# A scan of 12 layers over 8 images on one core: the spreading of the B and C rows moved to GpSimd, the first layer read from the input, stores placed by the step table, steps arranged anew

**Profiler page.** The page is one execution under the profiler, slowest core; times in us unless marked ns, Lnnn a source line. Parts: engine busy times, 40 slices in busy tenths (PEclk is TensorE's granted clock), DMA queues, the critical chain, the costliest instruction groups (busy, mean ns, idle before and its releaser), DMA issues. The chain is left out here.

```text
span 18830.1 us, 400222 instructions
## 1 busy us (share of the span) xinstructions
PE 16540.7 (88%) x117033; PEld 9411.3 (50%) x117033; DVE 17188.5 (91%) x16550; ACT 16942.8 (90%) x28657; POOL 16362.5 (87%) x7204
## 2 busy tenths in 40 slices
PE   7888888888888888888888888888888888888886
PEld 4555554555555555555555555555555455555553
DVE  7999999999999999999999999999999999999997
ACT  7999998999999999999999999999999999999995
POOL 7888888888888888888888888888888888888884
PEclk9999999999999999999999999999999999999998
DMA  4444444444444444444444444444444444444443
GB/s 142 135 133 135 134 132 133 131 133 134 135 132 133 136 135 129 135 136 132 135 133 134 133 133 132 135 136 133 135 134 134 135 132 131 135 136 133 133 133 107
DMA packets 1502686, 2507.10 MB, mean 133 GB/s; under 512 B 345552, under 2 KB 345952, under 8 KB 1486688
## 3 DMA queue, kind: packets, MB, share of 16 engines
q1 hardware_dynamic: 1500128, 2477.15, 42.2%
HBM read 2337.97 MB, written 146.99 MB: 132 GB/s over the span
## 5 line engine op out<-in xcount | busy, mean ns | idle before, releaser
L742 POOL TENSOR_TENSOR du<-u,bB 128x1024 f32<-128x1024 f32 x6144 | 14428.9, 2386 | 1049.2 <-DVE hE L818 595.9
L453 PE MATMUL psT<-const,hE 128*128 128x128 f32 x49152 | 7734.7, 288 | 1756.8 <-ACT hT L612 1715.5
L651 ACT ACTIVATE psA<-delta,negA 128x512 f32<-128x512 f32 x12288 | 8591.4, 699 | 754.1 <-DVE hE L818 666.2
L453 PEld LDWEIGHTS psT<-const,hE 128*128 128x128 f32 x49152 | 5466.3, 144 | 5945.8 <-ACT hT L612 4179.1
L818 DVE TENSOR_TENSOR_SCAN hE<-psA,hE,du 128x512 f32<-128x512 f32 x6144 | 7482.3, 1268 | 599.9 <-ACT psA L651 551.5
L612 ACT ACTIVATE hT<-psT 128x512 f32<-128x512 f32 x12288 | 7342.7, 598 | 603.4 <-PE psT L453 545.2
L818 DVE TENSOR_TENSOR_SCAN hE<-psA,du 128x512 f32<-128x512 f32 x6144 | 7131.5, 1206 | 528.3 <-ACT psA L651 513.9
L481 PE MATMUL psY<-hT,pick 128*32 128x256 f32 x49152 | 4215.9, 416 | 147.1 <-issue 77.4
L481 PEld LDWEIGHTS psY<-hT,pick 128*32 128x32 f32 x49152 | 1365.3, 151 | 2435.8 <-issue 1376.5
L569 PE MATMUL psD<-xp,w 128*128 128x512 f32 x3072 | 1659.5, 623 | 1.8 <-ACT xp L690 1.7
L784 POOL TENSOR_TENSOR u<-delta,xf 128x1024 f32<-128x1024 f32 x192 | 456.7, 2379 | 645.7 <-DVE delta L866 645.7
(11 more groups left out here) (111 smaller groups left out, 9550.4 us busy)
## 6 DMA issues: line engine op xcount, KB each, us to landing
bB<-b_rows SPq DMA_DIRECT2D x6144, 256.0 KB, 3.5
pick<-c_rows SPq DMA_DIRECT2D x1536, 256.0 KB, 3.8
w<-w_in SPq DMA_DIRECT2D x96, 1047.0 KB, 4.9
xc<-x_layers SPq DMA_DIRECT2D x192, 512.0 KB, 7.0
x_res<-x_layers SPq DMA_DIRECT2D x192, 512.0 KB, 6.2
x_layers<-x_res SPq DMA_DIRECT2D x192, 512.0 KB, 3.5
b_rows<-rows SPq DMA_DIRECT2D x384, 32.0 KB, 2.8
c_rows<-spread SPq DMA_DIRECT2D x384, 32.0 KB, 3.0
```

Source lines behind the costliest of these rows:

```text
L453: return pe.matmul(out, data, ident, start=start, stop=stop, is_transpose=True, skip_group_check=True)
L651: nc.scalar.activation(psA[:, h, :], delta[:, q % 2, h, :], ACT.Exp, scale=negA[par][:, h, n:n + 1]).then_inc(dA_ready, 1)
L742: nc.gpsimd.tensor_tensor(du[:, s % 4, :, :], u[:, q % 2, :, :], bB[:, ring, :].unsqueeze(1).broadcast_to([P, H2, T]), ALU.mult).then_inc( ...
```

**Starting point.**

| what | before |
|---|---|
| median of 3 runs | 18809.45 us (18808.38 to 18816.83) |
| profiled execution, its own time | 18831.84 us |
| its span | 18830.1 us |
| DVE (VectorE) busy | 17188.5 us (91%) |
| ACT (ScalarE) busy | 16942.8 us (90%) |
| PE (TensorE matmul) busy | 16540.7 us (88%) |
| POOL (GpSimd) busy | 16362.5 us (87%) |
| mean granted TensorE clock | 0.966 of full speed |

**Computes.**

```python
def _block(x, p):                       # x: (8, 1024, 256)
    skip = x
    mu = x.mean(-1, keepdims=True)
    var = ((x - mu) ** 2).mean(-1, keepdims=True)
    xn = (x - mu) / jnp.sqrt(var + LN_EPS) * ln_g + ln_b
    xp = jnp.einsum('bld,ed->ble', xn, pw) + pb
    z = jax.nn.silu(xp)
    xf = jax.nn.softplus(jnp.einsum('bld,ed->ble', xp, cfw) + cfb)
    x1 = _ssm(xf, dbcw, dtpw, dtpb, alog, dp)
    xb = jax.nn.softplus(jnp.einsum('bld,ed->ble', xp[:, ::-1, :], cbw) + cbb)
    x2 = _ssm(xb, dbcw, dtpw, dtpb, alog, dp)[:, ::-1, :]
    return x1 * z + x2 * z + skip

def _ssm(x, dbc_w, dtp_w, dtp_b, A_log, Dp):
    A = -jnp.exp(A_log)                 # 256 x 16
    delta, Bm, Cm = jnp.split(jnp.einsum('bld,ed->ble', x, dbc_w), [32, 48], axis=-1)
    delta = jax.nn.softplus(jnp.einsum('blr,dr->bld', delta, dtp_w) + dtp_b)
    # for each position: h = exp(delta*A)*h + delta*B*x ; y = sum over the 16 states of h*C
    return y + x * Dp
```

**Change tried.** Five things change. The spreading of the B and C rows (`spread`, 32 partitions x 512 elements, four times an item) leaves VectorE for GpSimd, and it reads `rows` in SBUF in place of the PSUM bank; the bank is now given back by ScalarE's copy to `rows`, and `rows` may be written again only after `spread_set`. The copy of the whole input to `x_dram` is dropped except for half an image; layer 0 reads `x_in`. The order of the first DMAs is changed. The stores of `x` and the loads of the residual are issued at steps computed from the table (`new1` at 128 gives 6 and 10 in place of 4 and 8; `new0` at 145 gives 23 and 27 in place of 21 and 25). Most entries of the two tables are moved by one to some steps.

```diff
-      ... "rows0": 43.5, "perm0": 44.5, "rows1": 65.0, "perm1": 66.0, "rows2": 78, "perm2": 79.0,
-      "rows3": 93.5, "perm3": 94.5, "rstd0": 24.0, "norm0": 26, "norm1": 48, "u0": 52, "u1": 74, "u2": 91, "u3": 105,
-      "neg0": 11.0, "neg1": 25, "diag": 68, "gw": 19, "new1": 130, "new0": 145 ...
+      ... "rows0": 43.5, "perm0": 49, "rows1": 64.5, "perm1": 76, "rows2": 78.0, "perm2": 84,
+      "rows3": 94.0, "perm3": 103, "rstd0": 28.0, "norm0": 29, "norm1": 48, "u0": 52, "u1": 74, "u2": 91, "u3": 107,
+      "neg0": 27.0, "neg1": 34, "diag": 60, "gw": 28, "new1": 128, "new0": 145 ...
+STORE = [DO[f"new{c}"] - 2 * STEPS + 6 for c in range(2)]
...
+            def layer_input(j):
+                return x_in if isinstance(j, int) and j < B else x_dram
...
             def store_rows(j, par, q):
-                sp.wait_ge(rows_set, SEGS * j + q + 1)
+                wait_freed(sp, j, par, f"dbc{q}")
                 sp.dma_start(b_rows[par, q], rows[0:N, :]).then_inc(rows_stored, 16)
-                wait_freed(sp, j, par, f"dbc{q}")
+                sp.wait_ge(spread_set, SEGS * j + q + 1)
                 sp.dma_start(c_rows[q]...
...
-                    if s == 4 and not first:
+                    if s == STORE[1] and not first:
                         store_x(i - 1, (b - 1) % B, 1)
-                    if s == 8 and not first:
+                    if s == STORE[1] + 4 and not first:
                         load_res(i - 1, (b - 1) % B, 0)
-                    if s == 21 and not first:
+                    if s == STORE[0] and not first:
                         store_x(i - 1, (b - 1) % B, 0)
-                    if s == 25:
+                    if s == STORE[0] + 4:
                         load_res(i, b, 1)
...
             sp.dma_start(const[:, :], const_in).then_inc(const_loaded, 16)
-            for p in range(2):
-                load_w(0, p)
-            for b in range(B):
-                for h in range(H2):
-                    sp.dma_start(x_dram[b, h], x_in[b, h]).then_inc(x_stored, 16)
-            sp.wait_ge(x_stored, 16 * 2 * B)
             load_xc(0, 0, 0)
+            load_w(0, 0)
             sp.wait_ge(zeros_set, 1)
...
+            load_w(0, 1)
+            sp.dma_start(x_dram[B - 1, :, :, 0, :], x_in[B - 1, :, :, 0, :]).then_inc(x_stored, 16)
             load_xc(0, 0, 1)
...
                     if t == DO[f"rows{q}"]:
                         wait_use(act, j, f"dbc{q}")
                         wait(act, rows_stored, 32 * (SEGS * j + q))
-                        nc.scalar.activation(rows[:, :], psD[bank], ACT.Copy).then_inc(rows_set, 1)
+                        wait(act, spread_set, SEGS * j + q)
+                        nc.scalar.activation(rows[:, :], psD[bank], ACT.Copy).then_inc(psd_free[bank], 1)
...
+                    if t == DO[f"perm{q}"]:                                   # GpSimd
+                        wait_freed(pool, j, par, f"dbc{q}")
+                        wait(pool, rows_stored, 32 * (SEGS * j + q))
+                        nc.gpsimd.tensor_tensor(spread[:, :, :].rearrange("n t b -> n b t"),
+                                                rows[0:2 * N, :].rearrange("n (b t) -> n b t", t=STRIP),
+                                                unit[0:2 * N, :].unsqueeze(2).broadcast_to([2 * N, BLKS, STRIP]),
+                                                ALU.mult).then_inc(spread_set, 1)
...
-                    if t == DO[f"perm{q}"]:                                   # VectorE
-                        wait(dve, rows_set, SEGS * j + q + 1)
-                        wait(dve, rows_stored, 32 * (SEGS * j + q))
-                        dve.tensor_scalar(spread[:, :, :].rearrange("n t b -> n b t"),
-                                          psD[bank][0:2 * N, :].rearrange("n (b t) -> n b t", t=STRIP),
-                                          1.0, None, ALU.mult).then_inc(psd_free[bank], 1)
```

More of the change, by code:

```diff
@@ L55 @@
 W_COLS = W_A + H2 * N
-AT = {"bias0": 15, "bias1": 16, "mean0": 18, "var0": 22, "proj00": 30, "proj01": 32, "conv00": 34, "conv01": 35,
[6 rows of a table removed]
-DO = {"center0": 20, "square0": 21.0, "log0": 23, "rstd0": 24.0, "norm0": 26, "center1": 42.0, "square1": 43,
[11 rows of a table removed]
+AT = {"bias0": 13, "bias1": 14, "mean0": 18, "var0": 22, "proj00": 30, "proj01": 32, "conv00": 35, "conv01": 37,
[6 rows of a table added]
+DO = {"center0": 20, "square0": 21.0, "log0": 23, "rstd0": 28.0, "norm0": 29, "center1": 42.5, "square1": 43.5,
[11 rows of a table added]
+STORE = [DO[f"new{c}"] - 2 * STEPS + 6 for c in range(2)]
 USES = tuple(sorted(AT, key=lambda name: (AT[name] % STEPS, -(AT[name] // STEPS))))
@@ L172, in scan_layers @@
         minus = sb("minus", [P, 1])
+        unit = sb("unit", [P, 1])
         y_save = sb("y_save", [P, TB, C])
@@ L197, in scan_layers @@
         sp_ready = sem("sp_ready")
-        rows_set = sem("rows_set")
+        spread_set = sem("spread_set")
         xn_done = sem("xn_done")
@@ L345, in load_xc @@
                     wait_use(sp, j - 1, "proj11")
-                sp.dma_start(xc[:, :, :], x_dram[b, :, :, c, :].rearrange("h p t -> p h t")
+                sp.dma_start(xc[:, :, :], layer_input(j)[b, :, :, c, :].rearrange("h p t -> p h t")
                              ).then_inc(xc_loaded, 16)
             def load_res(i, b, c):
-                sp.wait_ge(x_stored, 16 * 2 * B + i * 32 + (16 if c == 0 else 0))
-                sp.dma_start(x_res[:, :, :], x_dram[b, :, :, c, :].rearrange("h p t -> p h t")
+                sp.wait_ge(x_stored, 16 + i * 32 + (16 if c == 0 else 0))
+                sp.dma_start(x_res[:, :, :], layer_input(i)[b, :, :, c, :].rearrange("h p t -> p h t")
                              ).then_inc(res_loaded, 16)
             def store_rows(j, par, q):
-                sp.wait_ge(rows_set, SEGS * j + q + 1)
+                wait_freed(sp, j, par, f"dbc{q}")
                 sp.dma_start(b_rows[par, q], rows[0:N, :]).then_inc(rows_stored, 16)
-                wait_freed(sp, j, par, f"dbc{q}")
+                sp.wait_ge(spread_set, SEGS * j + q + 1)
                 sp.dma_start(c_rows[q].rearrange("(n t d) -> n t d", n=N, t=STRIP)[:, :, 0:BLKS],
@@ L446, in _ @@
             store_x(ITEMS - 1, B - 1, 0)
-            sp.wait_ge(x_stored, 16 * 2 * B + ITEMS * 32)
+            sp.wait_ge(x_stored, 16 + ITEMS * 32)
         @block.tensor
@@ L579, in dense @@
                         q, e = int(name[-2]), int(name[-1])
-                        wait(pe, rows_set, SEGS * j + q + 1)
+                        if bank_of(j, par, f"dbc{q}") != bank:
+                            wait_freed(pe, j, par, f"dbc{q}")
                         mm = pe.matmul(out, w[par][96:P, W_DT + e * P:W_DT + (e + 1) * P],
@@ L785, in dense @@
                                                 ALU.mult).then_inc(u_done, 1)
-            pool.wait_ge(ones_set, 3)
+            pool.wait_ge(ones_set, 4)
             pool.wait_ge(const_loaded, 16)
@@ L868, in dense @@
                                                          ).then_inc(psd_free[e], 1)
-                for q in range(SEGS):
-                    name = f"dbc{q}"
-                    bank = bank_of(j, par, name)
-                    if t == DO[f"perm{q}"]:
-                        wait(dve, rows_set, SEGS * j + q + 1)
-                        wait(dve, rows_stored, 32 * (SEGS * j + q))
-                        dve.tensor_scalar(spread[:, :, :].rearrange("n t b -> n b t"),
-                                          psD[bank][0:2 * N, :].rearrange("n (b t) -> n b t", t=STRIP),
-                                          1.0, None, ALU.mult).then_inc(psd_free[bank], 1)
             def tail(s):
@@ L885, in _ @@
             dve.memset(minus[:, :], -1.0).then_inc(ones_set, 1)
+            dve.memset(unit[:, :], 1.0).then_inc(ones_set, 1)
             dve.memset(hE[:, 0, :, :, :], 0.0).then_inc(zeros_set, 1)
```

**Outcome.** Run time went down by 2.3%.

The kernel after takes 18383.24 us (median of 4 runs, 18381.19 to 18385.46), the kernel before beside it 18813.14 us. The ratio is 0.9770, 95% interval 0.9758 to 0.9782: 430 us less. The forecast was 18545 us with a range from 18390, so the direction was right and the gain larger than forecast.

A forecast was written before the change was run, and what follows sets the result against it. The prediction took each item as bound by the exchange between VectorE and ScalarE, both almost full, with GpSimd ahead behind four buffers. Sum: 18809 - 232 (spreading) - 30 (start) = 18547, say 18545 us, range 18390 to 18730.

The forecast's parts named there:

- only 60% of it comes back: Spreading's 387 us leaves VectorE, then level with ScalarE's unchanged 170.9 us; 60% returns, 2.4 us an item, 232 us in all.
- the bank given back sooner: ScalarE's copy to rows releases the PSUM bank sooner; its gain counted within the 60% share, no size of its own.
- GpSimd takes the operation for almost nothing: GpSimd gains at least 409 us, 4.3 us an item against 24 us idle, staying least loaded of the three engines.
- feared cluster of u, gw and norm on GpSimd: u2, gw, norm0 in steps 27 to 29, 5.8 us: VectorE may wait for du, about 18900 us; chance of slower 0.09.
- The start: First matmul on the input waited 30.65 us behind the whole input's copy; without the copy about 30 us go.
- The rearranged tables count as zero: Moved entries of the two step tables were counted as zero gain, with a wide uncertainty.

**Why the direction was right and the forecast gain too small.**

**The main cause.** The gain comes from taking the spreading, 384 operations of 1.006 us, off VectorE. With that move alone (tables, start and stores as before) the kernel took 18427.0 us beside 18819.7: 393 us of the 430, where the operations are 386 us of VectorE work. The move did two things at once, though, and no run parts them: VectorE lost the work, and the PSUM bank that the operation held came free sooner for TensorE.

**The step that failed: only 60% of it comes back.** The forecast counted 232 us, as if ScalarE, by then as busy as VectorE, were a ceiling; the bank given back sooner was to be within that share. Measured were 393 us, 102% of the 386, give or take 8% by the interval. Two things were missed.

First, ScalarE's idle time was not spare room of its own but partly time spent waiting for the others. In the profiled runs ScalarE did the same work in the shorter span: busy 16942.8 us before and 16894.7 with the move alone, idle 1887 and 1520. Its waits for the scans fell from 666 to 528 us, and those for TensorE's transposes from 545 to 367. The exponential of a later step waits for a scan, and the scan for the exponential; an operation that stands between two scans can delay both. ScalarE's price was measured too: with 242 us of copies added on ScalarE the kernel after went from 18383 to 18534 us, that is 151 us, where ScalarE's busy time rose by 158 us and its idle time not at all (1419 and 1414). Equal busy times were engines taking turns, not two ceilings.

Second, the operation also held a PSUM bank for which TensorE waited, and a slow stretch of TensorE stood behind that wait. Waits of the kernel before (total us, times, longest): TensorE for the spreading, and VectorE for TensorE's convolution and for `du` of GpSimd:

```profile
DVE xb L861 <- PE psD L569: 300.0, 114, 5.5
...
PE psD L544 <- DVE spread L875: 118.0, 94, 1.3
...
DVE hE L818 <- POOL du L742: 37.5, 95, 2.5
```

The same two waits of VectorE with the move alone; TensorE's wait is gone:

```profile
DVE hE L828 <- POOL du L745: 208.9, 229, 2.8
DVE xb L871 <- PE psD L570: 4.5, 4, 1.6
```

Timeline of TensorE in the kernel before at one such place, then the same stretch by windows (PE, PEld, DVE, ACT, POOL busy, then the granted clock):

```profile
10181.39 0.60 PE L544 MATMUL psD<-w 128*128 128x1 f32 x4 [1.26 <-DVE spread L875]
...
10187.05 1.92 PE L569 MATMUL psD<-xp,w 128*128 128x512 f32 x2
```

```profile
10176.00:10180.00 4.00, 3.77 (x36) 2.33 (x34) 4.00 (x5) 3.68 (x8) 4.00 (x2) 1.00 0.47 176
10180.00:10184.00 4.00, 2.74 (x21) 2.17 (x20) 4.00 (x5) 2.51 (x6) 4.00 (x3) 0.80 0.60 148
10184.00:10188.00 4.00, 4.00 (x21) 2.67 (x20) 2.60 (x3) 3.12 (x8) 4.00 (x3) 0.50 0.62 211
10188.00:10192.00 4.00, 4.00 (x18) 1.55 (x16) 0.64 (x2) 2.89 (x4) 4.00 (x3) 0.85 0.21 70
```

TensorE waits 1.26 us for the spreading, is busy 2.74 of 4 us, and its granted clock then stands at 0.50 (1.2 GHz of 2.4). Two matmuls of the convolution take 1.92 us, TensorE runs late although it is busy all the time, and VectorE is busy 0.64 of 4 us. The same place with the move alone (timeline, then windows):

```profile
10122.28 0.50 PE L545 MATMUL psD<-w 128*128 128x1 f32 x4
...
10126.16 1.02 PE L570 MATMUL psD<-xp,w 128*128 128x512 f32 x2
```

```profile
10118.00:10122.00 4.00, 3.76 (x37) 2.42 (x36) 3.90 (x5) 3.64 (x8) 4.00 (x2) 1.00 0.56 182
10122.00:10126.00 4.00, 3.83 (x39) 2.81 (x38) 3.88 (x4) 3.80 (x9) 4.00 (x3) 1.00 0.34 118
10126.00:10130.00 4.00, 4.00 (x21) 1.60 (x19) 1.94 (x3) 3.98 (x7) 4.00 (x3) 1.00 0.72 258
```

No wait, and the clock stays at 1.00. The place is not a lucky pick: in the trace of the kernel before a stretch at half clock begins around this matmul in 81 of the 96 items, 546 us in all, and with the move alone in none. The mean granted clock rose from 0.966 to 0.985, that is from about 1280 us at half speed ((1 - 0.966) x 2 x 18830) to about 550. VectorE's wait for that convolution fell from 300 us to 4.5.

With the move alone VectorE's busy time fell by 295 us and its idle time by 121, together the 416 us between the two profiled spans. The 295 is less than the 386 of the operations, since neighbours overlap by a little and since VectorE's other operations became longer by some ns each (one form of the scan went from 1206 to 1213 ns), some 60 us in all. The 121 is the net of some 295 us less behind TensorE and 171 us more waiting for `du` from GpSimd, with small terms beside them. So the near 100% is a sum of terms that partly cancel, not a rate at which VectorE's time comes back, and that it is so near to the full length of the operations may be luck.

How much of the gain is the clock's and the bank's, and how much would have come without them, stays open: no run kept the clock down, or the bank held as long, with the move made. With the bank still given back by VectorE, through an operation of 0.12 us, the kernel took 18455.1 us, 28 above the move alone, with 46 us of such operations; so which engine gives the bank back is not the cause. But TensorE's waits at that place were shorter too in that run (39.5 us in 94, against 118.0 in 94), no stretch at half clock began there, and the mean clock was 0.985.

**GpSimd takes the operation for almost nothing: right.** Its cost was forecast at no less than 1.066 us and measured 1.077. With the operation cut to one element a partition the kernel after was only 15 us faster, for 344 us less of GpSimd work, which is not told from nothing. The feared cluster of u, gw and norm on GpSimd did not bring the slow outcome; over the whole run VectorE waited 195 us for `du` in the kernel after, and 209 with the move alone under the old step tables. The price that the forecast put on that outcome does not add up: some 4 us an item beyond what is saved are 384 us over 96 items, which gives about 19160 us with the 30 us of the start taken off, not 18900.

**The start: right.** Forecast about 30 us. The first matmul on the input starts 26.5 us sooner, and two kernels that differ by the start alone took 18427.0 and 18398.4 us, with overlapping intervals.

**The rearranged tables count as zero: right, within what can be told.** With the tables and store steps of before put back the kernel after took 18398.4 us, 15 us more, with overlapping intervals. No run measured the new tables with the spreading still on VectorE.

**The range.** It ended at 18390 us, 7 us above the result. Its lower end allowed for the whole 387 us and the start together (18392), but for nothing that the removed operation held up beyond its own length.

**What to carry to other kernels.**

Where two engines hand each other the work of every step, similar busy shares do not mean that the second will keep the gain of the first: let the forecast's range reach to the operation's full length and beyond, and look in the list of waits for who stood behind it, TensorE above all, since in this kernel a wait of 1.26 us for the operation was followed by a stretch at half clock. An engine that feeds the exchange through a ring of buffers can take such an operation nearly free while it has idle time, as GpSimd did here. When an operation moves to other operands, look at its duration in the new form before blaming the schedule.

**What the runs showed of the hardware.**

With the spreading left on VectorE and only its source changed from a PSUM bank to SBUF, its mean went from 1.006 to 1.871 us and the kernel was 1.1% slower. Single cases took 0.56 us with GpSimd pausing and 8.70 us with GpSimd working without a gap; the latter ended 0.45 us after GpSimd's last operation. VectorE was held not for one GpSimd instruction but over the end of one and four more in a row.

The Trainium skill, "SBUF — State Buffer", section "SBUF: two separate sides", states that VectorE and GpSimd share a port pair under an exclusive lock, which VectorE asks for in a two-port performance mode, and that the loser "fully blocks". The trace agrees that the two engines get in each other's way in one form only: the PSUM form never took longer than 1.07 us beside the same GpSimd work, the SBUF form up to 8.76 us. That the SBUF form ran in such a mode no run here shows. The Trainium skill, in the same section, has the pair taken for one whole instruction; here VectorE was held over the end of one and four more, and the measurement decides.

The granted clock at the place shown fell to 0.50 behind a single wait of 1.26 us in a kernel whose TensorE is busy 88% of the span. With the waits at that place down to 0.42 us on average (39.5 us in 94) or gone, no such stretch began there.
